# Far value of a query's own key tile taken from the right side, and two jobs' band products put together

**Profile.** How to read it: one execution, slowest core, us unless ns; L and a number is a source line. 1 busy time by engine, 2 the same in 40 slices (tenths; PEclk the granted TensorE clock), 3 DMA queues, 4 the chain that set the end, 5 groups by cost and what they waited for, 6 DMA issues and landing times. The chain is left out here.

```text
span 2954.5 us, 57935 instructions
## 1 busy us (share of the span) xinstructions
PE 2699.4 (91%) x24582; PEld 1326.1 (45%) x24582; DVE 1784.5 (60%) x2807; ACT 1381.3 (47%) x2572; POOL 633.5 (21%) x1308
## 2 busy tenths in 40 slices
PE   7779999999999999999999999899999659998996
PEld 4334344434434343444445344444433346675665
DVE  5576777777677777767777777777675222322112
ACT  3313555455455645555564555555456312223231
POOL 4330211122132112212221221222122201112112
PEclk9857999999999999999999999999999869999998
DMA  4920100110021002001100100110000221002000
GB/s 121 202 62 5 33 19 2 24 39 2 2 41 22 2 20 39 6 2 37 26 2 16 37 12 2 34 29 2 9 2 1 61 77 47 8 8 72 0 15 15
DMA packets 116758, 85.19 MB, mean 29 GB/s; under 512 B 64462, under 2 KB 111922, under 8 KB 116498
## 3 DMA queue, kind: packets, MB, share of 16 engines
q1 hardware_dynamic: 116498, 81.48, 12.0%
HBM read 54.06 MB, written 26.90 MB: 27 GB/s over the span
## 5 line engine op out<-in xcount | busy, mean ns | idle before, releaser
L814 ACT ACTIVATE pr<-st_ps 128x512 f32<-128x512 f32 x2048 | 1095.4, 597 | 820.3 <-PE st_ps L737 460.3
L888 DVE TENSOR_REDUCE mx<-sc_ps 128x1 f32<-128x1024 f32 x1024 | 1237.6, 1222 | 398.6 <-PE sc_ps L668 231.6
L862 POOL COPY pw<-pr 32x128 f32<-32x128 f32 (+2 forms) x1136 | 455.9, 401 | 1659.2 <-ACT pr L814 1600.3
L737 PE MATMUL st_ps<-qs,ks 105*128 105x512 bf16 (+9 forms) x2560 | 648.2, 345 | 88.5 <-ACT pr L814 60.7
L668 PE MATMUL sc_ps<-ks,qs 105*128 105x512 bf16 (+7 forms) x2304 | 671.7, 359 | 8.9 <-DVE mx L888 5.7
L756 PE MATMUL o_ps<-pr,vs 128*17 128x512 f32 (+9 forms) x5120 | 560.9, 526 | 0.1
L737 PEld LDWEIGHTS st_ps<-qs,ks 102*128 102x128 bf16 (+1 forms) x2560 | 189.9, 99 | 546.5 <-ACT pr L814 340.8
L668 PEld LDWEIGHTS sc_ps<-ks,qs 105*128 105x128 bf16 (+1 forms) x2304 | 219.9, 99 | 227.8 <-DVE mx L888 33.8
L1245 PE MATMUL hp_ps<-x1t,w1s 128*128 128x512 f32 x512 | 234.6, 613 | 20.4 <-ACT hid L1304 13.8
L679 PE MATMUL sc_ps<-ident,bt 128*32 128x96 f32 (+2 forms) x6016 | 246.6, 234 | 0.0
L1256 PE MATMUL op_ps<-w2s,hid 128*128 128x256 f32 x1024 | 223.6, 379 | 0.0
(11 more groups left out here) (159 smaller groups left out, 1345.8 us busy)
## 6 DMA issues: line engine op xcount, KB each, us to landing
qs<-q_parts SPq DMA_DIRECT2D x48, 256.0 KB, 4.1
ks<-k_parts SPq DMA_DIRECT2D x48, 256.0 KB
q_parts<-parts SPq DMA_DIRECT2D x32, 192.0 KB, 3.1
k_parts<-parts SPq DMA_DIRECT2D x32, 192.0 KB, 3.1
v_ones<-vst SPq DMA_DIRECT2D x8, 576.0 KB, 4.1
vs<-v_ones SPq DMA_DIRECT2D x8, 576.0 KB, 4.2
xn<-in_L_attn_hidden_states SPq DMA_DIRECT2D x8, 512.0 KB, 5.5
attended<-on SPq DMA_DIRECT2D x8, 512.0 KB, 3.8
```

The lines of the kernel that those rows point to most:

```text
L737: mm = pe.matmul(st[:, u % RING, a - CH * c:e - CH * c], ks[0:rows, buf, h, P * kt:P * kt + P], qs[0:rows, buf, c, h, a - CH * c:e - CH * ...
L814: act.activation(pr[:, s % RING, h, :], st[:, u % RING, :], ACT.Exp).then_inc(s_exp, 1)
L862: pool.tensor_copy(pw[dst:dst + k, :, :, q // EDGE % TPC, q // P], pr[src:src + k, s % RING, :, q - CH * c:q - CH * c + EDGE]).then_inc(s_ ...
L888: dve.tensor_reduce(mx[:, TPC * h + i, half:half + 1], sc[:, j % 2, :], AX.X, ALU.max).then_inc(s_dtk, 1)
```

**Starting point.**

| | before |
|---|---|
| median of 3 runs | 2952.63 us (2950.0 to 2953.6) |
| the profiled execution | 2956.17 us, span 2954.5 us |
| TensorE (PE) busy | 2699.4 us, 91% of the span |
| VectorE (DVE) busy | 1784.5 us, 60% |
| ScalarE (ACT) busy | 1381.3 us, 47% |
| GpSimd (POOL) busy | 633.5 us, 21% |
| 800 to 1200 us (attention), busy of 400 us | PE 377.90, DVE 292.30, ACT 224.21 |
| granted TensorE clock there | 0.98 |
| 400 to 2000 us: PE at L737 waited for ACT L814 | 42.3 us in 54 waits, longest 2.1 us |

**Reference program.**

```python
q, k, v = proj(Wq, bq), proj(Wk, bk), proj(Wv, bv)     # [2, 16, 2048, 16], float32
idx = jnp.clip(pos[None, :] - pos[:, None], -20, 20) + 20
attn = softmax((einsum('bhqd,bhkd->bhqk', q, k)
                + einsum('bhqd,qkd->bhqk', q, rel_k[idx])) / scale)
w = einsum('bhqk,bhkd->bhqd', attn, v) + einsum('bhqk,qkd->bhqd', attn, rel_v[idx])
```

**Modification.** The own key tile gets the right far value for all 128 queries: the right product of a maxima job now begins at the tile's first key, and the two 64-row products are gone. The table `line` becomes a single line of 256 with differences from the last row. The corrections then reach further left: the band products of the third and fourth quarter (`near_keys`) go from 96 and 64 keys to 128 keys each. Where both jobs of a step have band products, these are issued together after the second job's products and before the product with the values, and only then is each job marked as done. The corner between two tiles is multiplied with a triangle (`lower`) by VectorE alone instead of being copied by both engines. In the scores of the steps the right value likewise reaches to the end of the own tile.

```diff
+def near_keys(n, i, half):
+    qt = TPC * (n % QC) + i
+    q0 = P * qt
+    own = [(0, q0, 64, qt, EDGE), (1, q0, 96, qt, 2 * EDGE), (2, q0, P, qt, 3 * EDGE), (3, q0, P, qt, 4 * EDGE)]
+    beside = [(0, q0 - EDGE, EDGE, qt - 1, 5 * EDGE), (3, q0 + P, EDGE, qt + 1, 0)]
+    return [one for one in own + beside if 2 * CH * half <= one[1] < 2 * CH * (half + 1)]
...
-    moves = [(own[EDGE:2 * EDGE], flat[EDGE:2 * EDGE]), (own[HALF:P], flat[HALF:P])]
-    skip = max(0, P - MR - r0)
+    moves = [(own[0:EDGE], flat[EDGE:2 * EDGE]), (own[EDGE:2 * EDGE], flat[EDGE:2 * EDGE]), (own[HALF:P], flat[HALF:P])]
+    return moves
...
-                    for a, e, rows in ((max(lo, 0), min(hi, q0), K_LEFT), (max(lo, q0 + P), hi, K_RIGHT)):
+                    for a, e, rows in ((lo, min(hi, q0), K_LEFT), (max(lo, q0), hi, K_RIGHT)):
...
-                    if lo <= q0 < hi:
-                        for p0, rows in ((0, K_RIGHT), (HALF, K_LEFT)):
-                            pe.matmul(bank[p0:p0 + HALF, q0 - lo:q0 + P - lo], ...)
-                    for quad, a, n_k, kt, col in ((0, q0, 64, qt, 32), (1, q0, 96, qt, 64), (2, q0 + 32, 96, qt, 96),
-                                                  (3, q0 + 64, 64, qt, 128), (0, q0 - 32, 32, qt - 1, 160),
-                                                  (3, q0 + P, 32, qt + 1, 0)):
...
+            def corrected_maxima(job, j):
+                for quad, a, n_k, kt, col in near_keys(n, i, half):
+                    mm = pe.matmul(sc[EDGE * quad:EDGE * quad + EDGE, j % 2, ...], bt[...], ident[...],
+                                   start=False, stop=True, skip_group_check=True, tile_position=(0, EDGE * quad))
...
-                for i, (a, e, right) in enumerate(column_pieces(kt, c)):
+                for i, (a, e, right) in enumerate(column_pieces(kt, c, P)):
...
             for s in range(STEPS):
+                mine = len(steps[s])
                 scores(s, 0)
                 scores(s, 1)
-                mine = len(steps[s])
-                for i in range(mine):
-                    if i == 1:
-                        scores(s, 2)
-                        scores(s, 3)
-                    if i == 2:
-                        sums(s - 1)
+                if mine >= 2 and near(j) and near(j + 1):
                     job_on_pe(j)
-                    j += 1
-                if mine < 2:
                     scores(s, 2)
                     scores(s, 3)
-                if s and mine < 3:
+                    job_on_pe(j + 1)
+                    corrected_maxima(JOBS[j], j).then_inc(s_job, 1)
+                    corrected_maxima(JOBS[j + 1], j + 1).then_inc(s_job, 1)
+                else:
+                    if mine:
+                        whole_job(j)
+                    scores(s, 2)
+                    scores(s, 3)
+                    if mine >= 2:
+                        whole_job(j + 1)
+                if s:
                     sums(s - 1)
+                for i in range(2, mine):
+                    whole_job(j + i)
+                j += mine
...
+                    if k == P // KSTEP - 1:
+                        for dst, src in last_corner_moves(bt, sc[:, j % 2, :], batch):
+                            n = dst.shape[1]
+                            ins = dve.tensor_tensor(dst, src, lower[:, :].unsqueeze(1).to_broadcast([EDGE, n, MR]), ALU.mult)
```

More of the change, by code:

```diff
@@ L69, in score_lines @@
     first, last = rel[:, 0:1], rel[:, NREL - 1:NREL]
-    chain.link(eng, eng.memset(line[:, :, :], 0.0))
+    chain.link(eng, eng.memset(line[:, :], 0.0))
     o = P - 1
[L72 to L79, removed]
+    eng.tensor_scalar(line[:, 0:MR], rel[:, MR + 1:NREL], last, None, ALU.subtract)
+    eng.tensor_scalar(line[:, MR:o - MR], line[:, MR:o - MR], first, last, ALU.add, ALU.subtract)
+    eng.tensor_scalar(line[:, o - MR:o + MR + 1], rel[:, :], last, None, ALU.subtract)
+    chain.link(eng, eng.tensor_scalar(line[:, 2 * P - 1 - MR:2 * P - 1], rel[:, 0:MR], first, None, ALU.subtract))
 def value_lines(eng, chain, line, rel):
@@ L147, in project @@
         relv = sb("relv", [HD, NREL], F32)
-        linek = sb("linek", [HD, 2, LINE], F32)
+        linek = sb("linek", [HD, LINE], F32)
         linev = sb("linev", [HD, 2, P], F32)
-        restk = sb("restk", [HD, 2, LINE], F32)
-        partk = sb("partk", [HD, PARTS, 2, LINE], BF16)
+        restk = sb("restk", [HD, LINE], F32)
+        partk = sb("partk", [HD, PARTS, LINE], BF16)
         turned = sb("turned", [P, 2, HP], F32)
@@ L207, in tables @@
                 for r, part in enumerate(K_PART):
-                    sp.dma_start(t["line"][HD * r:HD * (r + 1), :, :], partk[:, part, :, :]).then_inc(s_table, 16)
+                    sp.dma_start(t["line"][HD * r:HD * (r + 1), :], partk[:, part, :]).then_inc(s_table, 16)
                 sp.wait_ge(s_mix, 1)
@@ L398, in tables @@
                 score_lines(dve, chain, linek, relk)
-                split_parts(dve, chain, [partk[:, i, :, :] for i in range(PARTS)], restk[:, :, :], linek[:, :, :])
+                split_parts(dve, chain, [partk[:, i, :] for i in range(PARTS)], restk[:, :], linek[:, :])
                 dve.memset(t["tiny"][0:1, 0:1], 0.0).then_inc(s_line, 1)
@@ L466, in place, with column_pieces @@
     return n, n % QC, ORDER[n % QC][i]
-def column_pieces(kt, c):
-    cut = min(max(P * kt + HALF, CH * c), CH * (c + 1))
+def column_pieces(kt, c, place):
+    cut = min(max(P * kt + place, CH * c), CH * (c + 1))
     return [(a, e, right) for a, e, right in ((CH * c, cut, True), (cut, CH * (c + 1), False)) if e > a]
@@ L517, in correction_moves, with last_corner_moves @@
         return moves
-    moves = [(own[EDGE:2 * EDGE], flat[EDGE:2 * EDGE]), (own[HALF:P], flat[HALF:P])]
-    skip = max(0, P - MR - r0)
+    moves = [(own[0:EDGE], flat[EDGE:2 * EDGE]), (own[EDGE:2 * EDGE], flat[EDGE:2 * EDGE]), (own[HALF:P], flat[HALF:P])]
+    return moves
+def last_corner_moves(bt, pair, batch):
+    src = pair.rearrange("p (r c h i) -> p c h i r", c=QC // 2, h=HG, i=TPC)
+    here = QC // 2 * batch
+    moves = []
     for i in range(TPC):
@@ L523, in correction_moves @@
         c0 = here + (1 if end else 0)
-        moves.append((bt[0:EDGE, c0:c0 + last, :, (i + 1) % TPC, r0 + skip - 3 * EDGE:r0 + half - 3 * EDGE],
-                      src[0:EDGE, 0:last, :, i, skip:half]))
+        moves.append((bt[0:EDGE, c0:c0 + last, :, (i + 1) % TPC, EDGE - MR:EDGE].rearrange("p c h x -> p (c h) x"),
+                      src[0:EDGE, 0:last, :, i, KSTEP - MR:KSTEP].rearrange("p c h r -> p (c h) r")))
     return moves
@@ L570, in attention @@
         zeros = sb("zeros", [KR, P], BF16)
+        lower = sb("lower", [EDGE, MR], F32)
         osb = sb("osb", [P, S], F32)
@@ L586, in attention @@
              "init_done")]
-        s_zero = sem("corners_zero")
+        s_zero, s_lower = sem("corners_zero"), sem("lower_ready")
         block = ctx.enter_context(nc.Block())
@@ L643, in queries @@
                     r = KSTEP * k + i
-                    mm = pe.matmul(sc[:, j % 2, w * i:w * (i + 1)], t["line"][:, 0 if r < HALF else 1, P - 1 - r:2 * P - 1 - r],
+                    mm = pe.matmul(sc[:, j % 2, w * i:w * (i + 1)], t["line"][:, P - 1 - r:2 * P - 1 - r],
                                    tiles[:, :, r],
                                    start=(w * i % CH == 0), stop=True, skip_group_check=True)
-                mm.then_inc(s_job, 1)
+                return mm
             def maxima(job, j):
@@ L655, in maxima @@
                     pe.wait_ge(s_k[buf], K_LOADS * (g // 2 + 1))
-                    pe.wait_ge(s_init, 2)
+                    pe.wait_ge(s_init, 1)
                     pe.wait_ge(s_atk, corrected_by_act(g, 0))
@@ L670, in maxima @@
                             fresh = False
-                    if lo <= q0 < hi:
-                        for p0, rows in ((0, K_RIGHT), (HALF, K_LEFT)):
-                            pe.matmul(bank[p0:p0 + HALF, q0 - lo:q0 + P - lo], qs[0:rows, buf, c, h, P * i + p0:P * i + p0 + HALF],
-                                      ks[0:rows, buf, h, q0:q0 + P], start=False, stop=True, skip_group_check=True)
-                    for quad, a, n_k, kt, col in ((0, q0, 64, qt, 32), (1, q0, 96, qt, 64), (2, q0 + 32, 96, qt, 96),
-                                                  (3, q0 + 64, 64, qt, 128), (0, q0 - 32, 32, qt - 1, 160),
-                                                  (3, q0 + P, 32, qt + 1, 0)):
[L678 to L682, removed]
+                return mm
+            def corrected_maxima(job, j):
+                _, n, h, i, half = job
+                q0 = P * (TPC * (n % QC) + i)
+                for quad, a, n_k, kt, col in near_keys(n, i, half):
+                    mm = pe.matmul(sc[EDGE * quad:EDGE * quad + EDGE, j % 2, a - 2 * CH * half:a - 2 * CH * half + n_k],
+                                   bt[:, kt // TPC, h, kt % TPC, col:col + EDGE], ident[:, a - P * kt:a - P * kt + n_k],
```

(60 more changed lines are left out.)

**Predicted.** TensorE sets the attention stage's pace, but joining would make it wait for exponentials, with three score buffers. Terms gave about +2.4 us a group, +19 us over eight groups, rounded down to +15: 2968 us, range 2925 to 3005 us.

**Effect.** The edit cost 1.6% of the run time.

| | before | after |
|---|---|---|
| median of 4 runs | 2953.11 us (2950.0 to 2971.5) | 3005.61 us (3002.9 to 3008.4) |
| ratio | | 1.0165, 95% interval 1.0122 to 1.0207 |
| span of the profiled execution | 2954.5 us | 3001.2 us |
| TensorE busy | 2699.4 us | 2610.7 us |
| TensorE idle (span less busy) | 255.1 us | 390.5 us |

What follows compares the result with a forecast made beforehand.

Steps and rivals of the forecast that it cites:

- First job done, reduction, addition, exponential, next scores: Attention, pair of steps with and without band additions: cycle through VectorE and ScalarE takes 8.8 us, longer than 7.63.
- About 6.9 us of TensorE work for the pair: Attention, same pair of steps: TensorE's work after saving 0.25 us on a plain step, 0.4 us with bands.
- The correction products cover part of the waits in the third chunk, +0.3 us a group: Third chunk of each of eight groups: correction products (L644) fill part of TensorE's waits, leaving only +0.3 us.
- The other terms: Per group: +3.6 us in the second chunk, +0.5 in the fourth, -2.0 in steps with near jobs but no additions.
- The counts: Attention steps by the step orders: 80 with both near jobs and band additions; 256 steps saving if waits stay short.
- The way to the other side: Attention: waits short, TensorE stays the limit, 256 steps save about 0.25 us each, 2890 us; chance of faster 0.26.

**Why the prediction was right in its direction and too small.**

**The outcome and its main cause.** The kernel went from 2953.1 to 3005.6 us; 2968 us had been predicted, with a range of 2925 to 3005 us, so the time lies 0.6 us above its upper end. The cause is the joining of the two jobs' band products. The same change with the joining undone took 2882.6 us, 123 us less, and the kernel before with the joining alone 3073.7 us. Joining delays the mark of the first job to the end of the second job's products, and both jobs reach VectorE together. Its reductions (1.22 us each) then stand ahead of the band additions of the scores, the exponentials wait for these, and TensorE waits for an exponential before it can write one of three score buffers. TensorE's wait for exponentials at the scores was 60.7 us before, 177.1 us after and 69.6 us with the joining undone. Two experiments show that the way leads through VectorE. With its reductions in the joined jobs cut to half their columns and TensorE's work unchanged the kernel took 2905.1 us. With only the last two additions of a step moved ahead of the first reduction it took 2963.7 us.

**"First job done, reduction, addition, exponential, next scores": right.** The cycle was put at 8.8 us for a pair of steps, one with additions and one without, that took 7.63 us before. In the trace after, such a pair of the third chunk takes 9.29 us, with waits of 1.04 and 0.73 us at the two predicted places: the scores of the fourth head, and the second scores of the next step. In the second chunk pairs grew from 7.9 to about 9.0 us. The sum had 1.0 us in it for delays between engines; in the third chunk's pair that was 0.5 us too little.

**"About 6.9 us of TensorE work for the pair": right where it can be seen.** Joined steps without additions took 3.40 to 3.48 us, so two take 6.9 us (the savings of 0.25 and 0.4 us named beside it give 6.98). A joined step with additions was not timed apart from its waits. But work that bounds nothing is worth nothing: TensorE's busy time did fall, by 88.7 us, and its idle time rose by 135.4 us.

**The correction products cover part of the waits in the third chunk, +0.3 us a group: the term that was mis-sized.** Over eight groups that is 2.4 us; the third chunk grew by 39.1 us in all, 2.9 us in a typical group (67.1 to 70.0). At most 7 us of it are the granted clock. The correction products, which make the near-diagonal corrections for a later group, take TensorE 1.8 us, but the waits before the fourth head's scores come before them in the step. They also had to wait for a joined reduction themselves (0.24 us in the pair of 9.29 us), and 0.56 us of waiting for an exponential was left in the step behind.

**The other terms came out nearly as put.** Over eight groups the second chunk grew by 32.9 us where 28.8 us (3.6 us each) had been forecast. The first and fourth, for which +0.5 and -2.0 us a group had been put down together, 12 us less in all, became 9.2 us shorter. So the chunks made +62.8 us in place of +19 us, and 36.7 us of the excess are the third chunk's. The counts were slightly high: 78 steps, not 80, have both near jobs and additions, and 245 steps, not 256, are joined.

**A gain without a term.** Against that stand 15.6 us that were won ahead of the first chunk, whose first value product came at 239.5 us instead of 255.1 us. There TensorE's granted clock was back at 2.4 GHz at 209 us, and before only at 258 us; 5.1 us of the gain lie ahead of the first maxima or correction product and came without the change too. Without these 15.6 us the kernel would have been clearly above the range: that the total came so near to its end owes something to luck.

**The clock** has a small part in the loss. One minus the granted clock, summed from 400 to 2000 us, was 29.0 us before, 41.0 us after and 30.7 us with the joining undone. That is 10 us of the 123 us between the last two.

**The way to the other side** was put at 2890 us if the waits stayed short. With the reductions shortened, which takes most of the added waits away, 2905.1 us was measured, and without joining 2882.6 us.

**What the prediction missed** is that the change's other half alone is worth 70 us. It had priced both halves together, at 0.25 us for a plain step, on the steps of one chunk where a plain step takes 3.66 us. In the second and fourth chunk, where the two 64-row products stand between whole-array products, such a step took 3.9 us before. It takes 3.64 us with the right far value and no joining, and 3.47 us with joining on top. Two parts of the other half can be told apart. Putting a job's band products behind both banks' products, with all else as before, took 2938.0 us, and the pair of the third chunk went from 7.63 to 7.36 us by it. The right far value with its wider bands brought that pair to 7.30 us only, but it shortened the fourth chunk from 59.3 to 57.1 us, at full clock in both traces. Of the 55 us between 2938.0 and 2882.6 us, 16 us are the fourth chunk's, 9 us an earlier start of attention, and up to 32 us the granted clock; why the clock falls less often stays open.

**What to carry to other kernels.**

When work of a saturated engine is reordered to save switches, look first at what is marked done later by it. Here 0.4 us saved in two steps cost 1.8 us of waiting, because the next engine takes its work in a fixed order and the delayed item stood ahead of something urgent. An in-order engine with 40% idle time can still be in the cycle: walk the cycle once around, with every link's duration and delay, before counting any saving. A change with two halves should be timed as two: one of these won 2.6% and the other gave back more than that.

**What was not expected of the hardware.**

TensorE's granted clock differs between versions that do nearly the same work. One minus the granted clock, summed from 400 to 2000 us, was 29.0 to 41.0 us in three versions and 58.0 to 71.7 us in five others. It fell from 2.4 to 1.2 GHz in 15 to 30 stretches of 3.4 or 6.8 us. In the changed kernel's trace 15 of 16 came just behind an idle stretch of TensorE of 1.2 to 2.9 us, but it was idle for over 1 us 40 times in these 1600 us, and before, 4 of 15 had no idle stretch just ahead (at 1197 us, for one). Ahead of attention, too, the clock came back some 45 us earlier in the five versions with the right far value (202 to 210 us) than in the three with 64-row products (252 to 258 us). Differences of 20 to 40 us between versions can come from this alone, and no run here tells what sets it.
